# A vision-transformer layer with four experts: where the routing, the list writes and the shift of the first weights stand

### What does this kernel compute?

```python
patches = _patchify(x, P)                                   # 64 x 196 x 768
h = jnp.einsum('bnd,ed->bne', patches, W) + b               # 64 x 196 x 192
...
q = (hidden_states @ wq.T + bq) * scaling                   # on layernorm(h)
k = hidden_states @ wk.T + bk
v = hidden_states @ wv.T + bv
...
attn = jax.nn.softmax(jnp.einsum('bqd,bkd->bqk', q, k), axis=-1)
out = jnp.einsum('bqk,bkd->bqd', attn, v)                   # heads joined, then
return out @ wo.T + bo                                      # added to h
...
gate_logits = jnp.einsum('bte,en->btn', x, Wg) + bg         # on layernorm(h)
top = jnp.argmax(gate_logits, axis=-1)
h = jax.nn.gelu(jnp.einsum('bte,neh->nbth', x, W1) + b1[:, None, None, :], approximate=False)
y = jnp.einsum('nbth,nhe->nbte', h, W2) + b2[:, None, None, :]
out = jnp.einsum('bte,btn->bte', y, onehot)                 # HID = 768, 4 experts
```

### What does the change do?

Three things change. The eight shift products and their sixteen additions, which followed all groups, now go one by one into the slots 0 to 7 of the last group's last step, behind the other work of the slot. The routing, in two bursts on DVE before (step 1 slot 10, step 2 slot 1), is cut into four: `hot` (step 1 slot 10, four operations), `seen` (step 2 slot 1, four), `start` (step 2 slot 6, two) and `place` (step 2 slot 10, five), with the two products in step 2 slot 5 instead of slot 0. The seven list writes, two of which were in step 2, are all in step 3, the last three in its last slot. The arithmetic is the same.

```diff
--- before.py
+++ after.py
@@ -86,8 +86,8 @@
 WO_SLOT = 10
 ADD_SLOT = 11
 D_SLOTS = ((1, 5, 8, 9), (1, 5, 8, 9), (8, 9), (1, 5, 8, 9))
-ROUTE = ((1, "hot", 10), (2, "route", 0), (2, "place", 1))
-LISTS = ((2, 5), (2, 6), (3, 5), (3, 5), (3, 6), (3, 11), (3, 11))
+ROUTE = ((1, "hot", 10), (2, "seen", 1), (2, "route", 5), (2, "start", 6), (2, "place", 10))
+LISTS = ((3, 3), (3, 4), (3, 5), (3, 9), (3, 11), (3, 11), (3, 11))
 MAXIMA = (("negmax", 7), ("trM", 9), ("shift", 9))
 
 LATE = ("bn", "aggr")
@@ -757,6 +757,8 @@
                                 scores(image + 1, i + 1, made[1])
                             scores_T(image, i, slot)
                             do_jobs(bd, i, slot, image)
+                            if bd.kind == "last" and i == GI - 1 and slot < 2 * NE:
+                                shift_w1(slot)
                             if made and made[0] == 2:
                                 scores(image + 2, i + 2, made[1])
                             if slot in (5, 9):
@@ -764,22 +766,20 @@
                             elif slot == 1 and not (bd.kind == "first" and i == 0):
                                 pv(image - 1, (i - 1) % GI, bd.parity if i else 1 - bd.parity, 2)
 
-                def shift_w1():
-
-
-                    pe.wait_ge(w1_loaded, 16 * 8)
-                    pe.wait_ge(pick_step, 4)
-                    for e in range(NE):
-                        for f in range(2):
-                            n = 2 * e + f
-                            wait(pe, shift_added, n - 1)
-                            pe.matmul(s_bank[f][:, 0:HID // 2], shift_of[:, e, :],
-                                      shift_rows[:, f * HID // 2:(f + 1) * HID // 2],
-                                      start=True, stop=True).then_inc(shift_written, 1)
+                def shift_w1(n):
+
+
+                    e, f = n // 2, n % 2
+                    if n == 0:
+                        pe.wait_ge(w1_loaded, 16 * 8)
+                        pe.wait_ge(pick_step, 4)
+                    wait(pe, shift_added, n - 1)
+                    pe.matmul(s_bank[f][:, 0:HID // 2], shift_of[:, e, :],
+                              shift_rows[:, f * HID // 2:(f + 1) * HID // 2],
+                              start=True, stop=True).then_inc(shift_written, 1)
 
                 pe.wait_ge(wtok_loaded, 16)
                 all_bodies(pe, run)
-                shift_w1()
 
             @block.scalar
             def _(act):
@@ -963,7 +963,7 @@
                 def over_experts(a):
                     return a.unsqueeze(1).to_broadcast([TP, NE, NT])
 
-                def hot_experts(bd, i):
+                def hot_experts(bd, i, job):
                     group, par, _ = bd.finished(i, "route")
                     n = [0]
 
@@ -971,6 +971,16 @@
                         n[0] += 1
                         chain(ins, route_step, group * ROUTE_STEPS + n[0])
 
+                    if job == "seen":
+                        n[0] = HOT_STEPS - 3
+                        step(dve.tensor_tensor(pick[:, :, :], pick[:, :, :], over_tiles(desc_sb[:, :]), ALU.mult))
+                        step(dve.tensor_reduce(top[:, :], pick[:, :, :].rearrange("p e t -> p t e"), AX.X, ALU.max))
+                        step(dve.tensor_tensor(hot[:, :, :], pick[:, :, :], over_experts(top[:, :]), ALU.is_equal))
+                        dve.tensor_tensor_scan(seen[:, :, :].rearrange("p e t -> p (e t)"), mask_sb[:, :],
+                                               hot[:, :, :].rearrange("p e t -> p (e t)"), 0.0, ALU.mult,
+                                               ALU.add).then_inc(seen_made, 1)
+                        assert n[0] == HOT_STEPS
+                        return
                     dve.wait_ge(logit_made, 2 * (group * NT + NT))
                     dve.wait_ge(rstd2_made, group * NT + NT)
                     step(dve.tensor_tensor(logit[:, :, :], logit[:, :, :], over_experts(h2[:, par, :, E + 1]),
@@ -979,16 +989,9 @@
                     step(dve.tensor_reduce(top[:, :], logit[:, :, :].rearrange("p e t -> p t e"), AX.X, ALU.max))
 
                     step(dve.tensor_tensor(pick[:, :, :], logit[:, :, :], over_experts(top[:, :]), ALU.is_ge))
-                    step(dve.tensor_tensor(pick[:, :, :], pick[:, :, :], over_tiles(desc_sb[:, :]), ALU.mult))
-                    step(dve.tensor_reduce(top[:, :], pick[:, :, :].rearrange("p e t -> p t e"), AX.X, ALU.max))
-                    step(dve.tensor_tensor(hot[:, :, :], pick[:, :, :], over_experts(top[:, :]), ALU.is_equal))
-
-                    dve.tensor_tensor_scan(seen[:, :, :].rearrange("p e t -> p (e t)"), mask_sb[:, :],
-                                           hot[:, :, :].rearrange("p e t -> p (e t)"), 0.0, ALU.mult,
-                                           ALU.add).then_inc(seen_made, 1)
-                    assert n[0] == HOT_STEPS
-
-                def places_of(bd, i):
+                    assert n[0] == HOT_STEPS - 3
+
+                def places_of(bd, i, job):
                     group, par, earlier = bd.finished(i, "route")
                     n = [HOT_STEPS]
 
@@ -996,10 +999,13 @@
                         n[0] += 1
                         chain(ins, route_step, group * ROUTE_STEPS + n[0])
 
-                    bank, read, m = reader(bd, i, "route", 0)
-                    step(dve.tensor_tensor(start[:, :], bank[0:TP, 0:NE], places[:, :], ALU.add))
-                    dve.tensor_tensor(places[:, :], bank[0:TP, NE:2 * NE], places[:, :], ALU.add).then_inc(read, 1)
-                    dve.wait_ge(read, m + 1)
+                    if job == "start":
+                        bank, read, m = reader(bd, i, "route", 0)
+                        step(dve.tensor_tensor(start[:, :], bank[0:TP, 0:NE], places[:, :], ALU.add))
+                        dve.tensor_tensor(places[:, :], bank[0:TP, NE:2 * NE], places[:, :], ALU.add).then_inc(read, 1)
+                        dve.wait_ge(read, m + 1)
+                        return
+                    n[0] += 1
                     step(dve.tensor_tensor(place[:, :, :], seen[:, :, :], over_tiles(start[:, :]), ALU.add))
                     step(dve.tensor_tensor(place[:, :, :], place[:, :, :], hot[:, :, :], ALU.mult))
                     step(dve.tensor_reduce(place1[:, :], place[:, :, :].rearrange("p e t -> p t e"), AX.X, ALU.add))
@@ -1049,10 +1055,10 @@
                             logits(bd, i, *arg)
                         elif job == "moments2":
                             moments2(bd, i, arg)
-                        elif job == "hot":
-                            hot_experts(bd, i)
-                        elif job == "place":
-                            places_of(bd, i)
+                        elif job in ("hot", "seen"):
+                            hot_experts(bd, i, job)
+                        elif job in ("start", "place"):
+                            places_of(bd, i, job)
                         elif job == "negmax":
                             split_max(image + 1)
 
@@ -1080,6 +1086,8 @@
                             if made and made[0] == 2:
                                 row_max(image + 2, made[1])
                             do_jobs(bd, i, slot, image, late=True)
+                            if bd.kind == "last" and i == GI - 1 and slot < 2 * NE:
+                                add_shift(slot)
 
                 dve.memset(o_bank[:, :], 0.0).then_inc(o_cleared, 1)
                 dve.memset(hnT[KC:KC + 1, :, :], 1.0).then_inc(consts_set, 1)
@@ -1110,6 +1118,16 @@
                 dve.tensor_tensor(one_at[:, :], ident[:, 0:1], ident[:, 64:65], ALU.add).then_inc(pick_step, 1)
                 dve.wait_ge(wqk_ordered, 2)
                 dve.memset(onT[KC:KC + 1, :, :], 1.0).then_inc(consts_set, 1)
+                def add_shift(n):
+                    e, f = n // 2, n % 2
+                    if n == 0:
+                        dve.wait_ge(w1_loaded, 16 * 8)
+                    dve.wait_ge(shift_written, n + 1)
+                    half, some = slice(f * HID // 2, (f + 1) * HID // 2), slice(64 * f, 64 * f + 64)
+                    dve.tensor_tensor(w1a_sb[:, e, half], w1a_sb[:, e, half], s_bank[f][:, 0:HID // 2], ALU.add)
+                    dve.tensor_tensor(w1b_sb[some, e, :], w1b_sb[some, e, :], s_bank[f][some, 0:HID // 2],
+                                      ALU.add).then_inc(shift_added, 1)
+
                 def tile_table():
 
                     n = [0]
@@ -1144,14 +1162,6 @@
 
                 all_bodies(dve, run)
                 tile_table()
-                dve.wait_ge(w1_loaded, 16 * 8)
-                for e in range(NE):
-                    for f in range(2):
-                        dve.wait_ge(shift_written, 2 * e + f + 1)
-                        half, some = slice(f * HID // 2, (f + 1) * HID // 2), slice(64 * f, 64 * f + 64)
-                        dve.tensor_tensor(w1a_sb[:, e, half], w1a_sb[:, e, half], s_bank[f][:, 0:HID // 2], ALU.add)
```

(2 more changed lines are left out.)

### What does the profiler show before the change?

The page is one execution under the profiler, slowest core; times in us unless marked ns, Lnnn a source line. Parts: engine busy times, 40 slices in busy tenths (PEclk is TensorE's granted clock), DMA queues, the critical chain, the costliest instruction groups (busy, mean ns, idle before and its releaser), DMA issues. The chain is left out here.

```text
span 1857.8 us, 50676 instructions
## 1 busy us (share of the span) xinstructions
PE 1694.7 (91%) x14254; PEld 1402.6 (75%) x14255; DVE 1157.2 (62%) x3751; ACT 830.7 (45%) x1916; POOL 983.4 (53%) x1551
## 2 busy tenths in 40 slices
PE   5689999999999999989999999999749999999999
PEld 4467777777777777777777777777529999999998
DVE  2236867677676866867777776776664444444443
ACT  1245555455465555555555555555402222222222
POOL 4424656465555645546555565655224555555554
PEclk8779999999999999999999999999859999999999
DMA  4363434344443434444444444434111111111111
GB/s 129 84 145 103 118 89 126 92 113 111 106 119 92 130 94 114 118 95 115 106 109 104 107 127 103 113 84 127 38 30 37 44 44 43 43 41 43 43 44 38
DMA packets 169973, 165.46 MB, mean 89 GB/s; under 512 B 122038, under 2 KB 138898, under 8 KB 169610
## 3 DMA queue, kind: packets, MB, share of 16 engines
q1 hardware_dynamic: 153322, 142.33, 29.9%
q0 software_dynamic: 13344, 19.74, 3.8%
q10 hardware_dynamic: 3072, 0.61, 0.2%
HBM read 113.43 MB, written 48.82 MB: 87 GB/s over the span
## 5 line engine op out<-in xcount | busy, mean ns | idle before, releaser
L1019 DVE TENSOR_REDUCE nmax<-s_bank 98x2 f32<-98x392 f32 x768 | 425.3, 561 | 288.1 <-PE s_bank L676 266.6
L878 ACT ACTIVATE prob<-st_bank 98x392 f32<-98x392 f32 x768 | 380.4, 497 | 403.2 <-PE st_bank L694 356.5
L676 PE MATMUL s_bank<-kst,qst 96*98 96x196 bf16 x1536 | 273.3, 262 | 44.2 <-DVE nmax L1019 30.6
L676 PEld LDWEIGHTS s_bank<-kst,qst 96*98 96x98 bf16 x1536 | 165.4, 127 | 150.0 <-DVE nmax L1019 78.6
L694 PE MATMUL st_bank<-qst,kst 98*98 98x196 bf16 x1536 | 256.1, 256 | 11.8 <-DMA qst<-nT 9.7
L1199 POOL TENSOR_TENSOR qkT<-qkT,part 96x448 f32<-96x448 f32 x112 | 116.1, 1037 | 259.9 <-ACT part L787 259.9
L1474 ACT ACTIVATE hT<-h_bank 128x768 f32<-128x768 f32 x101 | 81.9, 811 | 340.0 <-PE h_bank L1432 325.6
L1440 PE MATMUL y_bank<-x_sb,hT 128*128 x1212 | 214.0, 326 | 1.0 <-DVE y L1513 1.0
L1491 DVE TENSOR_SCALAR xn<-got 128x192 f32<-128x192 f32 x202 | 73.4, 403 | 215.7 <-DMA got<-token_rows,row_idx 215.7
L1440 PEld LDWEIGHTS y_bank<-x_sb,hT 128*128 128x128 f32 x1212 | 194.6, 190 | 1.6 <-issue 1.5
L694 PEld LDWEIGHTS st_bank<-qst,kst 98*98 98x98 bf16 x1536 | 158.7, 128 | 36.5 <-issue 20.7
(11 more groups left out here) (131 smaller groups left out, 2912.6 us busy)
## 6 DMA issues: line engine op xcount, KB each, us to landing
x_sb<-xT_dram SPq DMA_DIRECT2D x112, 336.0 KB, 3.1
parts<-part SPq DMA_DIRECT2D x384, 73.5 KB, 3.1
qst<-parts SPq DMA_DIRECT2D x384, 73.5 KB, 2.3
kst<-parts SPq DMA_DIRECT2D x384, 73.5 KB, 2.3
token_rows<-h SPq DMA_DIRECT2D x16, 594.1 KB, 4.9
x_sb<-w_dram SPq DMA_DIRECT2D x1, 2304.0 KB, 12.0
qst<-nT ACTq DMA_DIRECT2D x128, 4.6 KB
expert_lists<-tok_now,place_i POOLq DMA_INDIRECT x112
```

Of the source, the lines that this page charges most:

```text
L676: mm = pe.matmul(s_bank[hd % S_BANKS][0:QC, k * TOK:(k + 1) * TOK], qst[0:SK, f, s, k * QC:(k + 1) * QC], kst[0:SK, f, s, :], start=True, ...
L878: act.activation(prob[:, prob_of(i, slot), :, :], st_bank[slot % 2][0:QC, 0:2 * TOK].rearrange("p (k t) -> p k t", k=2), ACT.Exp, scale=fl ...
L1019: dve.tensor_reduce(nmax[:, :, stack_of(hd)], s_bank[hd % S_BANKS][0:QC, 0:2 * TOK].rearrange("p (k t) -> p k t", k=2), AX.X, ALU.max, neg ...
```

### What were the times without the change?

| | before |
|---|---|
| median of 3 runs | 1851.11 us (1850.48 to 1856.99) |
| the profiled execution's own time | 1860.07 us |
| its span | 1857.8 us |
| PE busy | 1694.7 us (91%) |
| DVE busy | 1157.2 us (62%) |
| POOL (GpSimd) busy | 983.4 us (53%) |
| ACT busy | 830.7 us (45%) |

### What happened to the run time?

The edit cost 2.0% of the run time.

The changed kernel takes 1887.82 us (median of 7 runs) beside 1851.11 us for the kernel before (7 runs). The ratio is 1.0201, 95% interval 1.0167 to 1.0235: 2% slower, where 0.6% faster was forecast. One of the seven executions of the changed kernel, at 1918.39 us, was in a slow state and is left out of the ratio; the other six lie between 1881.46 and 1901.09 us.

What follows compares the result with a forecast made beforehand. TensorE was taken to set the pace in the image loop, with only its gaps to win. 1851.1 - 10 (loop) - 1.5 (loop's end) gave about 1840 us, range 1825 to 1853; faster 0.57, within half a per cent 0.32, slower 0.11.

Steps and rivals of the forecast that it cites:

- the cut of the routing: First DVE routing burst, eight operations, cut in half: shorter TensorE wait for the row maximum, at most about 0.5 us per group.
- The gain in the loop: Image loop, 15 groups: moved list writes and halved burst save at most 21 us; 10 us taken, half met again elsewhere.
- A third wait: Next group's first normalization, held up by three list writes in the last slot: TensorE idles 0.8 us more per group.
- The shift: End of the loop: 5.5 us come off behind it, the last step grows by 4 us; net 1.5 us saved.
- The way to the other side that was named: Last-slot list writes delay normalization, 0.8 us per group, and the grown last step eats the tail's gain: about 1862 us.

Runs made afterwards that it cites:

- the bank swap alone: Kernel before, no work moved; in step 2 of the middle groups `patchA5` and the second attention-output transpose swap work banks: 1860.26 us beside 1853.1 us, ratio 1.004.

### Why was the prediction wrong?

**The main cause.** The loss is a wait for a buffer that the moved routing product caused without touching it. The three work banks, the buffers into which TensorE writes its short products, go round in the order of the jobs in the table; a slot is one head's turn in it. Once the product of the routing stood in slot 5 instead of slot 0, the q and k product of slot 7 no longer took the bank that is read in slot 4, but the one that the second division reads in DVE's slot 6, and the moved `start` additions stood ahead of that division. TensorE idled 1.61 us there in each group. With that division alone moved one slot earlier, and all else as changed, the kernel took 1833.44 instead of 1887.82 us, and went from 2.0% slower to 1.1% faster than before. Putting the routing back in its old slots instead, with the division where it was, removed the wait too and took 1835.06 us, so it is the wait that counts and not the earlier division as such. This is shown. The wait alone outweighs all that the change gains.

**Why 1.61 us cost 54 us.** The wait lengthens the shortest group, one at full clock, from 75.6 to 77.4 us; over 14 groups that is an estimated 14 x 1.8 = 25 us. The rest goes with TensorE's clock: in the loop of the changed kernel's trace the granted clock fell from 2.4 to 1.2 GHz 14 times between 200 and 1300 us, 12 of them within 1.1 us of the end of one of its 14 waits, and stayed down for 3.4 to 13.7 us each. Without the shift in the last step 10 of the 14 waits had a fall as near. Over 14 groups it was at half clock for 143 us; with the division earlier, for 24 us. The 14 groups of the two profiled executions differ by 77 us, more than the medians, and that of the changed kernel was 13 us above its median. Without the shift in the last step the loops with and without the wait differ by 46 us, and the medians, 1870.32 and 1816.89 us, by 53 us. The Trainium skill's page "TensorE: Matmul & The Clock Gate", section "A second HAM failure mode: psum-queue depth-cycling", tells of a kernel that cycles through PSUM banks, in which short, frequent idle times between groups of matmuls make the clock swing between full and half and so cost throughput. This trace agrees in that: a bank wait of 1.61 us, then a stretch of 10.2 us at a granted clock of 0.50. What makes one wait bring the clock down and another not stays open: TensorE's waits for the row maximum, the rotation and a normalized tile sum to 48.7 us between 400 and 1200 us in the kernel before, and these with the bank wait to 46.3 us in the changed one, yet before there was 53 us at half clock over 14 groups, and after 143. With the bank swap alone in the kernel before, the wait was 1.22 us, none of its 13 instances between 200 and 1300 us had a fall within 1.1 us, half-clock time stayed at 56 us, and the kernel lost 7 us. So the turned rotation alone does not make the whole loss, and the pieces on DVE without the bank wait make none; the loss came with both. The bank swap in a loop whose list writes had moved was not tried.

**The step that failed: the cut of the routing as work on DVE alone.** The prediction counted the cut of the routing as a shorter burst on DVE, worth 0.5 us in each group, and put the move of its two products, about 0.5 us on TensorE, at nothing without a reason. In its place the runs showed a bank wait of 1.61 us in each group, worth 54 us. The prediction did not list which bank each later job takes. That list, made from the table of jobs alone, shows the new dependence before any run.

**The gain in the loop: its mechanism was right, and the clock was left out.** It was said that the two list writes hold back the rotation of q and k and that the first DVE burst holds back the row maximum, 21 us at most and 10 us after losses to other waits. Both waits shrank: the rotation's from 1.1 to 0.2 us at most, and the maximum's by 3.5 us in all between 400 and 1200 us. With the bank wait and the shift taken away, the rest of the change took 1816.89 beside 1853.1 us, a gain of 36 us. Not all of it is waiting saved. Groups in which the clock never fell alternate between a short and a long one, 76.5 and 78.1 us in the kernel before and 75.7 and 76.5 us here, so that an estimate of the direct gain is 14 x 1.2 = 17 us, inside the 10 to 21 us that were named. The rest goes with the clock, which the prediction left out: 25 us at half clock over 14 groups, against 53 us before. A third wait, which was feared to grow, bears on this. TensorE waited 1.16 us for a normalized tile in each group of the kernel before, and 5 of the clock's 9 falls between 200 and 1300 us stand within 1.6 us behind one; with the list writes moved it waited 0.8 us. The moved list writes seem to make nearly all of the gain: with and without the cut of the routing, and without the bank wait, the kernel took 1833.44 and 1835.06 us, which is within noise.

**The shift: the gain was right, its price was not.** It was said that 5.5 us come off behind the loop, and that the last step grows by 4 us. The first is shown: from the last places of the routing to the second phase, 17.35 us became 11.7 us, and the list writes then set the end. But the last step went from about 10.4 to about 28 us. Both kernels have the same wait of 0.97 us before the first head's scores in that step; before, the clock stayed at 2.4 GHz for the rest of the step, and with the shift it fell to 1.2 GHz 1.7 us after the first shift product began. Each of the last six shift products took 1.64 us on TensorE where the first took 0.91, 11.9 us for all eight instead of the 5.3 that was counted, and the attention between them ran at half clock too. With the shift alone moved, the kernel lost 9 us (1863.27 beside 1854.16 us); on top of the other two parts it lost 16.5 us. The traces bear out a cost, though not each of these sizes: from the start of the last step to the first transfer of the second phase it was 42.5 to 43.1 us in the four kernels with the shift behind the table, and 54.5 to 55.5 us in the four with it in the step, some 12 us more. In all four with it the clock fell 1.0 to 2.3 us after the first shift product began; in the four without it the clock stayed up until the step's attention was done. Why these products, which fill 16 rows, go with a fall was not tried.

**The way to the other side that was named happened only at its end.** It was feared that three list writes in the last slot hold up the next group's normalization. TensorE's wait for a normalized tile fell from 1.2 to 0.8 us at most. The other half of that fear, that the grown last step eats the gain at the end, did happen, by the 12 us above. The kernel with the routing in its old slots and the list writes moved took 1835.06 us, 1% faster than before.

**The sum.** Taken one upon the other, in ratios of the measured times to the kernel before: routing and list writes without the bank wait 0.979; with the shift 0.989; with the bank wait 1.020. So the parts are -2.1, +1.0 and +3.1%. Taken the other way, the shift alone is +0.5%, and routing and list writes with the bank wait are +1.3%; the two together cost more than the sum of each alone, by 0.2%, which is within their intervals.

### What carries over to other kernels?

Where buffers go round by a counter, moving one small user changes the partner of every later user until the count comes round again; print the rotation of before and after and ask of each job who reads its bank last and in which slot. Undo one part at a time: here the routing and list writes were worth 2%, and a wait that one moved division removes hid it. And price a wait on TensorE by whether the clock falls behind it, not by its own length: the Trainium skill's page "Perfetto Trace Analysis", section "Optimization Strategy", says that a gap that repeats on the engine that should be saturated can mean too few buffers, and here the repeating gap of 1.61 us was a wait for a bank. With the same three banks it went once one reader came a slot earlier, so the order of the readers is the thing to look at before the count of buffers; more banks were not tried.

### What did the runs show of the hardware that was not expected?

Equal sums of short waits gave very different clocks. The kernel before waited 48.7 us in three kinds of waits up to 1.6 us between 400 and 1200 us, and ran its 14 groups with 53 us at half clock; the changed kernel waited 46.3 us in those shown and had 143 us. With the division earlier, 12 of 14 groups never left full clock. The wait's own length did not settle it either: of 14 bank waits of 1.61 us in the changed kernel 12 had a fall of the clock within 1.1 us of their end, of 14 in the kernel without the moved shift 10 had, and of 13 of 1.22 us in the kernel with swapped banks none had, while of 14 waits of 1.16 us for a normalized tile in the kernel before 5 had one within 1.6 us behind them.

A kernel's own runs differ with the clock: the changed kernel's seven runs lie between 1881.46 us, at a mean granted clock of 0.941, and 1918.39 us, at 0.921, and the profiled executions of the two kernels with the same loop, with and without the moved shift, had 143 and 82 us at half clock in it.
